# Another order for the blocks of TensorE's, ScalarE's and VectorE's queues in a fused attention and expert kernel

**Trace summary.** The page is one execution under the profiler, slowest core; times in us unless marked ns, Lnnn a source line. Parts: engine busy times, 40 slices in busy tenths (PEclk is TensorE's granted clock), DMA queues, the critical chain, the costliest instruction groups (busy, mean ns, idle before and its releaser), DMA issues.

```text
span 2195.8 us, 46876 instructions
## 1 busy us (share of the span) xinstructions
PE 2117.7 (96%) x16008; PEld 1683.6 (77%) x16008; DVE 1657.7 (75%) x3785; ACT 1532.2 (70%) x4693; POOL 1337.9 (61%) x1957
## 2 busy tenths in 40 slices
PE   5989999999999999999999999999999999999897
PEld 4767788777777777877787787787778778777685
DVE  6887777777777777777777778777777777777665
ACT  4766777777677677767767777776777767677574
POOL 5656655576564765557656566656755575665654
PEclk8999999999999999999999999999999999999999
DMA  5112111122211221102221032110222112211135
GB/s 188 54 39 75 45 54 59 32 71 77 74 44 33 95 63 64 59 28 85 67 75 44 28 99 64 63 56 26 89 66 75 44 62 65 69 58 47 61 99 159
DMA packets 84251, 145.71 MB, mean 66 GB/s; under 512 B 9776, under 2 KB 62896, under 8 KB 83888
## 3 DMA queue, kind: packets, MB, share of 16 engines
q1 hardware_dynamic: 77872, 125.93, 17.8%
q0 software_dynamic: 6144, 16.79, 2.5%
HBM read 102.05 MB, written 40.63 MB: 65 GB/s over the span
## 4 chain that ended last, share of the span: by engine, by line
PE 85%; DVE 7%; ACT 3%; issue 2%; POOL 2%; DMA 0%; POOLq 0%; DVEq 0%
PE ps_g L679 34%; PE ps_g L777 13%; PE ps_s L754 13%; PE ps_g L768 12%; PE ps_g L741 5%; PE ps_s L757 4%; PE ps_g L785 3%; PE ps_g L706 1%; ACT prob L574 1%; DVE qk_sin L961 1%; DVE neg_max L975 1%; DVE acc L937 1%; ACT prob_t L582 1%; POOL x_dram L507 1%; DVE ss L964 1%
## 5 line engine op out<-in xcount | busy, mean ns | idle before, releaser
L488 POOL TENSOR_TENSOR qk_rot<-qk_cos,qk_sin 128x128 f32<-128x128 f32 x1024 | 474.4, 486 | 705.1 <-DVE qk_sin L961 692.7
L679 PE MATMUL ps_g<-w_qkv,xn_t 128*128 128x384 f32 (+1 forms) x3072 | 612.3, 348 | 7.9 <-DVE k_t L969 5.2
L574 ACT ACTIVATE prob<-ps_s,neg_max 128x256 f32<-128x256 f32 (+3 forms) x1024 | 535.5, 537 | 112.8 <-DVE neg_max L975 112.7
L679 PEld LDWEIGHTS ps_g<-w_qkv,xn_t 128*128 128x128 f32 x3072 | 528.5, 190 | 21.4 <-DVE k_t L969 13.3
L975 DVE TENSOR_REDUCE neg_max<-ps_s 128x2 f32<-128x512 f32 (+3 forms) x512 | 417.6, 819 | 100.2 <-PE ps_s L757 92.6
L560 ACT ACTIVATE qk_sq<-ps_g 128x256 f32<-128x256 f32 x512 | 197.2, 385 | 359.6 <-PE ps_g L679 357.1
L582 ACT ACTIVATE prob_t<-ps_g 128x512 f32<-128x512 f32 (+2 forms) x768 | 378.7, 532 | 81.5 <-PE ps_g L768 74.8
L494 POOL TENSOR_TENSOR rms_inv<-ss,neg_half 128x8 f32<-128x8 f32 x256 | 423.0, 1652 | 0.0
L768 PE MATMUL ps_g<-ident,prob 128*128 128x128 f32 x2560 | 374.7, 276 | 4.5 <-ACT prob L574 2.7
L754 PE MATMUL ps_s<-k_t,q_t 64*128 64x256 f32 (+3 forms) x3072 | 373.8, 348 | 0.0
L499 POOL TENSOR_TENSOR qk_rot<-qk_rot,rms_inv 128x256 f32<-128x256 f32 x512 | 306.9, 621 | 20.1
(11 more groups left out here) (98 smaller groups left out, 2338.0 us busy)
## 6 DMA issues: line engine op xcount, KB each, us to landing
w_tile<-w_dram SPq DMA_DIRECT2D x120, 512.0 KB, 3.6
x_rows_s<-x_dram SPq DMA_DIRECT2D x120, 128.0 KB, 2.1
y_dram<-y_rows_s SPq DMA_DIRECT2D x120, 128.0 KB, 1.7
xin<-in_x SPq DMA_DIRECT2D x16, 512.0 KB, 4.7
out<-acc SPq DMA_DIRECT2D x15, 512.0 KB, 2.9
w_dram<-w_tile SPq DMA_DIRECT2D x8, 512.0 KB, 2.9
x_dram<-xn SPq DMA_DIRECT2D x2, 1920.0 KB, 15.9
y_back<-in_expert_t SPq DMA_DIRECT2D x8, 256.0 KB, 4.4
```

The lines of the kernel that those rows point to most:

```text
L488: r = pool.tensor_tensor(rot[:, :, a, :], cos[:, :, a, :], sin[:, :, 1 - a, :], ALU.add)
L574: r = act.activation(prob[:, n % 2, h, 0:w], ps_s[n % 2][:, h, 0:w], ACT.Exp, bias=neg_max[:, i, h:h + 1], scale=1.0, accum_out=row_sum[:, ...
L679: r = pe.matmul(ps, lhs(a, c), rhs(b, c), start=(c == parts[0] and (a, b) == TERMS[0]), stop=(c == parts[-1] and (a, b) == TERMS[-1]))
```

**Starting point.**

- median of three runs: 2210.46 us (2209.58 to 2212.76)
- the profiled execution's own time: 2197.97 us
- its span: 2195.8 us
- its granted TensorE clock, share of full speed: 0.993
- TensorE (PE) busy: 2117.7 us, 96%
- VectorE (DVE) busy: 1657.7 us, 75%
- ScalarE (ACT) busy: 1532.2 us, 70%
- GpSimd (POOL) busy: 1337.9 us, 61%
- chain that ended last, by engine: PE 85%; DVE 7%; ACT 3%; issue 2%; POOL 2%

**Computes.**

```python
xn = layernorm(x)
q, k, v = split(xn @ wqkv.T)               # 16 heads of 64
q, k = rope(rmsnorm(q, q_norm_w)), rope(rmsnorm(k, k_norm_w))
attn = softmax(where(causal, q @ k.T * 64 ** -0.5, -inf)) @ v
chosen = argmax(xn @ gate_w.T)             # one of 8 experts
out = x + attn @ wo.T + xn + xn @ expert_w[chosen].T
```

**Patch.** The blocks of `unit(u)` in the queues of TensorE, ScalarE and VectorE stand in another order, and `uses(u)` gives out the banks to match. The blocks themselves are the same, and so are the queues of GpSimd and of the DMAs. On TensorE the transposes of the sorted rows come first, the first expert and the projection stand ahead of the fourth scores, and the next unit's first scores come two blocks of queries, keys and values after the transposes of queries and keys, not three.

```diff
--- before.py
+++ after.py
@@ -294,31 +294,31 @@
 
             found = []
             tiles = sorted_tiles(u)
+            found += [f"xs{i}" for i in tiles[0:2]]
             if live(u + 1):
                 found += ["qkv3"]
             if live(u - 1):
                 found += ["inv", "o"]
             if live(u):
-                found += ["pt0.0"]
-            found += [f"xs{i}" for i in tiles[0:2]]
-            if live(u):
-                found += ["pt1.0", "pt1.1"]
+                found += ["pt0.0", "pt1.0", "pt1.1"]
+            found += [f"ex{i}" for i in tiles[0:1]] + [f"xs{i}" for i in tiles[2:3]]
             if turns_x(u):
                 found += ["xt0", "xt1"]
-            found += [f"ex{i}" for i in tiles[0:1]] + [f"xs{i}" for i in tiles[2:3]]
             if projection(u):
                 found += ["proj"]
+            found += [f"ex{i}" for i in tiles[1:3]]
             if live(u):
                 found += ["pt2.0", "pt2.1"]
             if live(u + 1):
                 found += ["kt", "qt"]
-            found += [f"ex{i}" for i in tiles[1:3]]
             if ranks_in(u) is not None:
                 found += ["rank"]
+            if live(u + 2):
+                found += ["qkv0", "qkv1"]
             if live(u):
                 found += ["pt3.0"]
             if live(u + 2):
-                found += ["qkv0", "qkv1", "qkv2"]
+                found += ["qkv2"]
             return tuple(found)
 
         @lru_cache(None)
@@ -609,42 +609,41 @@
 
             def unit(u):
                 tiles = sorted_tiles(u)
-                if live(u + 1):
-                    take_qkv(u + 1, 3)
                 if live(u):
                     softmax(u, 0)
-                if live(u - 1):
-                    take_inverse(u - 1)
-                if live(u):
-                    softmax(u, 1)
-                    take_pt(u, 0)
                 for i in tiles[0:2]:
                     take_xs(u, i)
                 if live(u - 1):
-                    take_o(u - 1)
-                if live(u):
+                    take_inverse(u - 1)
+                if live(u + 1):
+                    take_qkv(u + 1, 3)
+                if live(u):
+                    softmax(u, 1)
+                    take_pt(u, 0)
+                    take_pt(u, 1)
                     softmax(u, 2)
-                    take_pt(u, 1)
                 if turns_x(u):
                     take_xt(batch_of(u) + 1)
                 for i in tiles[0:1]:
                     take_ys(u, i)
                 for i in tiles[2:3]:
                     take_xs(u, i)
-                if live(u):
-                    softmax(u, 3)
+                for i in tiles[1:3]:
+                    take_ys(u, i)
+                if live(u - 1):
+                    take_o(u - 1)
+                if live(u):
                     take_pt(u, 2)
                 if live(u + 1):
                     take_qk(u + 1)
-                for i in tiles[1:3]:
-                    take_ys(u, i)
+                if live(u):
+                    softmax(u, 3)
                 if live(u + 2):
                     take_qkv(u + 2, 0)
                     take_qkv(u + 2, 1)
+                    take_qkv(u + 2, 2)
                 if live(u):
                     take_pt(u, 3)
-                if live(u + 2):
-                    take_qkv(u + 2, 2)
 
             def high_weights(n):
                 dst, src = tuple(weight_chunks())[n]
@@ -788,46 +787,46 @@
 
             def unit(u):
                 tiles = sorted_tiles(u)
+                for i in tiles[0:2]:
+                    transpose_xs(u, i)
+                if live(u):
+                    scores(u, 1)
                 if live(u + 1):
                     qkv(u + 1, 3)
-                if live(u):
-                    scores(u, 1)
                 if live(u - 1):
                     transpose_inverse(u - 1)
                     values(u - 1)
                 if live(u):
                     transpose_probs(u, 0)
                     scores(u, 2)
-                for i in tiles[0:2]:
-                    transpose_xs(u, i)
-                if live(u):
                     transpose_probs(u, 1)
-                if turns_x(u):
-                    transpose_xn(batch_of(u) + 1)
-                if live(u):
-                    scores(u, 3)
                 for i in tiles[0:1]:
                     expert(u, i)
                 for i in tiles[2:3]:
                     transpose_xs(u, i)
+                if turns_x(u):
+                    transpose_xn(batch_of(u) + 1)
                 if projection(u):
                     project(u)
+                if live(u):
+                    scores(u, 3)
+                for i in tiles[1:3]:
+                    expert(u, i)
                 if live(u):
                     transpose_probs(u, 2)
                 if live(u + 1):
                     transpose_qk(u + 1)
-                for i in tiles[1:3]:
-                    expert(u, i)
                 if ranks_in(u) is not None:
                     ranks(u)
-                if live(u):
-                    transpose_probs(u, 3)
                 if live(u + 2):
                     qkv(u + 2, 0)
                     qkv(u + 2, 1)
-                    qkv(u + 2, 2)
                 if live(u + 1):
                     scores(u + 1, 0)
+                if live(u):
+                    transpose_probs(u, 3)
+                if live(u + 2):
+                    qkv(u + 2, 2)
 
             pe.wait_ge(s_masks_pe, 1)
             transpose_xn(0)
@@ -1003,55 +1002,55 @@
 
             def unit(u):
                 tiles = sorted_tiles(u)
+                for i in tiles[0:2]:
+                    take_xs(u, i)
                 if live(u):
                     row_max(u, 1)
-                if live(u) and pair_of(u) == START_PAIR:
-                    start_rows(batch_of(u))
                 if live(u + 1):
                     rope_products(u + 1, 3)
-                if live(u + 1) and pair_of(u) == CHOOSE_PAIR:
-                    choose(batch_of(u) + 1)
                 if live(u - 1):
                     normalise_o(u - 1)
-                if live(u):
-                    row_max(u, 2)
-                for i in tiles[0:2]:
-                    take_xs(u, i)
-                if live(u - 1):
-                    take_o(u - 1)
-                if live(u) and batch_of(u) + 1 < B and pair_of(u) == STATS_PAIR:
-                    row_stats(batch_of(u) + 1)
-                if live(u):
-                    row_max(u, 3)
-                if turns_x(u):
-                    take_xt(batch_of(u) + 1)
                 if live(u) and batch_of(u) + 1 < B and pair_of(u) == NORM_PAIR:
                     normalise_x(batch_of(u) + 1)
-                if 0 <= u < E:
-                    split_weights(u)
+                if live(u):
+                    row_max(u, 2)
                 if slots_in(u) is not None:
                     find_slots(slots_in(u))
                 for i in tiles[2:3]:
                     take_xs(u, i)
+                if live(u) and batch_of(u) + 1 < B and pair_of(u) == STATS_PAIR:
+                    row_stats(batch_of(u) + 1)
+                if turns_x(u):
+                    take_xt(batch_of(u) + 1)
+                if live(u + 1) and pair_of(u) == CHOOSE_PAIR:
+                    choose(batch_of(u) + 1)
                 if projection(u):
                     take_projection(u)
-                if ranks_in(u) is not None:
-                    take_rank(u)
-                if live(u + 1):
-                    take_qk(u + 1)
-                if live(u + 2):
-                    rope_products(u + 2, 0)
-                    rope_products(u + 2, 1)
                 b = added_in(u)
                 if b is not None:
                     for rows in row_parts(b):
                         add_experts(b, rows)
+                if live(u - 1):
+                    take_o(u - 1)
+                if live(u) and pair_of(u) == START_PAIR:
+                    start_rows(batch_of(u))
+                if live(u):
+                    row_max(u, 3)
+                if live(u + 1):
+                    take_qk(u + 1)
+                if ranks_in(u) is not None:
+                    take_rank(u)
+                if live(u):
+                    invert_sums(u)
+                if live(u + 2):
+                    rope_products(u + 2, 0)
+                    rope_products(u + 2, 1)
+                if live(u + 1):
+                    row_max(u + 1, 0)
+                if 0 <= u < E:
+                    split_weights(u)
                 if live(u + 2):
                     rope_products(u + 2, 2)
-                if live(u):
-                    invert_sums(u)
-                if live(u + 1):
-                    row_max(u + 1, 0)
 
             def low_weights(n):
                 dst, src = tuple(weight_chunks())[n]
```

More of the change, by code:

```diff
@@ L611, in unit @@
                 tiles = sorted_tiles(u)
+                if live(u):
+                    softmax(u, 0)
```

(48 more changed lines are left out.)

**Predicted.** The prediction took TensorE to bound the kernel: 2210.5 us, minus 9 for the inverted sums, minus 4 for the projection's bank, plus 5 for new waits, gives 2202 us, with a range of 2187 to 2230 us.

**After the run.** The edit saved 2.7% of the run time.

| | before | after |
|---|---|---|
| median, us | 2211.3 | 2151.17 (2150.26 to 2151.36) |
| ratio, 95% interval | | 0.9728 [0.9711, 0.9744] |
| traced execution: time, span, us | 2197.97, 2195.8 | 2150.26, 2148.1 |
| TensorE busy, instructions | 2117.7 us, x16008 | 2090.9 us, x16008 |
| TensorE's share of the chain that ended last | 85% | 94% |

The change takes 60.1 us off the median, seven times the forecast of 8.5 us. The spans of the two traces differ by 47.7 us only: the traced execution of before was 13 us faster than its median. A second trace of the kernel before, taken with the experiments, has a span of 2204.7 us; where it is used it is called the second trace of before.

The account below looks back on a forecast made before the run.

Parts of the forecast that it names:

- TensorE bounds the kernel, and the change can only remove or add idle time: Between 100 and 2100 us TensorE is busy 1962 of 2000 us; all its instructions stay, so only idle time can change.
- 9 us for the inverted sums: TensorE's wait for inverted row sums: asked for one 1.2 us projection block later, about 9 of 14.3 us should go.
- 4 us for the projection's bank: TensorE's wait for the bank the projection holds: released sooner, so 4 of 15.2 us should go.
- the single 5.3 us wait: The longest of TensorE's recorded waits for the inverted row sums, which the prediction left in place.
- 5.2 us and less for the rest: TensorE's recorded waits other than those for inverted sums, projection's bank and rotated queries and keys: 5.2 us and less.
- Row statistics, choice and slot finding still stand ahead of the projection's addition: Work still ahead of the projection's addition, given as limiting the saving on its bank to 4 of 15.2 us.
- I charge 5 us for new waits in units with extra work of VectorE: In units with extra VectorE work the 0.3 us spare before the next first scores is gone: 5 us added.
- 0.3 us to spare, so an ordinary unit keeps TensorE full: Next unit's first scores follow after 3.3 us, queries' second part is ready after 2.98: 0.3 us spare instead of 1.7.
- The strongest way to the other side: ScalarE's and VectorE's in-order queues bring queries 0.5 us later; 0.2 us wait in 128 units adds 26 us: 2228 us.

**Why the prediction was wrong.**

The main cause of the 60.1 us: in the old order VectorE's occasional blocks stood in front of what TensorE needed next (the projection's addition, which frees a PSUM bank; the inversion of the softmax sums; the fourth row maximum), and those units ran longer. The new order gives these blocks room. Of the 59.1 us by which the stretch between the first and the last unit's transposes of inverted sums became shorter, 47.7 lie in units with the splitting of the weights, row statistics, choice, slots or experts' rows; an ordinary unit fell by 0.07 us, from 16.15 to 16.08.

What the parts are worth was measured by taking each back alone:

| taken back or done alone | us | against |
|---|---|---|
| eight occasional blocks of VectorE at their old places among the repeating ones | +17.8 | the changed kernel |
| fourth scores ahead of expert and projection, with their row maximum and softmax | +14.6 | the changed kernel |
| the next unit's first scores behind all three blocks of queries, keys and values | +7.0 | the changed kernel |
| VectorE's end of the unit in the old order | +121.9 | the changed kernel |
| three occasional blocks moved in the old order | -7.7 | the kernel before |

The first four are differences of medians from different sets of executions, in which the kernel before took 2208.9 to 2211.3 us; measured against the kernel before of its own set, each is 1 to 2.5 us larger.

The first three were not taken back together, so they need not add up, and the fourth shows that they can't: TensorE's new order with VectorE's old end of a unit is 62.9 us slower than the kernel before. That the gain lies in the units with occasional blocks is measured. How much of the 60.1 us the first two rows cover together was not measured, and what the rest owes to TensorE asking for the inverted sums one block later, to VectorE making them sooner, to ScalarE's order or to the new turn of the PSUM banks was not taken apart and stays open.

Point by point:

- "TensorE bounds the kernel, and the change can only remove or add idle time": right of the work. The 16,008 matmuls are the same, and TensorE's share of the chain that ended last rose from 85% to 94%. But the recorded busy time was read as fixed, and it is not, as the next point shows.
- The step that failed is the size of the gain: 9 us for the inverted sums and 4 us for the projection's bank, taken out of the list of recorded waits (14.3 and 15.2 us). These entries fell to 0.3 and 1.8 us, 27.4 us in all, of which 4.1 us came back under another name in the unit of the single 5.3 us wait; so leaving that one out of the forecast was sound. And the list holds only part of the time that TensorE lost. Within the kernel before, a unit with experts' rows took 16.88 us against 16.15 for an ordinary one, 0.73 us more, where the list has 0.57. A unit with row statistics took 16.77 us, 0.62 us more, and the list has nothing there: TensorE is counted as busy throughout. Over the whole trace, 26.8 of the 47.7 us of span were busy time of the same matmuls. The Trainium skill says in "Perfetto Trace Analysis", section "Tensor Engine Instruction (MATMUL, LD_WEIGHTS)", that a TensorE instruction's reported end is worked out from its size and is not observed. The traces fit that, with 16,008 matmuls at 2117.7 and at 2090.9 us; that it is the whole reason why the list comes out short is not shown.
- "5.2 us and less for the rest" of the recorded waits: a misreading. There is also one wait of 9.3 us for the first normalised rows, at the start of the kernel. It is 9.3 us after the change too and bears on nothing in the forecast.
- "Row statistics, choice and slot finding still stand ahead of the projection's addition", hence 4 of 15.2 us: true of the order, wrong as a reason. What counts is how much work TensorE has meanwhile that doesn't need the addition. In the new order the thirteen slot operations start right behind the third row maximum, while TensorE is at the expert and has the projection and the fourth scores still to come, and the wait fell from 0.93 to 0.15 us. With the fourth scores put back ahead of the projection it was 1.05 us again. The three blocks named are not all either: 6.6 of the 15.2 us lay in units 3 to 6, where the splitting of the weights stood ahead of that addition, and the change moved it to the end of the unit.
- "I charge 5 us for new waits in units with extra work of VectorE": too small for the new waits and swamped by what the same units gained. The first scores now wait 9.6 us for the second part of the queries, all of it in units in which GpSimd gathers experts' rows; the units with the splitting of the weights, row statistics, choice, slots or added experts' rows became 47.7 us shorter.
- "0.3 us to spare, so an ordinary unit keeps TensorE full": right; such units took 16.08 us against 16.15. With the spare widened by putting the first scores last, the 9.6 us of waits went away and the kernel was still 7.0 us slower.
- The strongest way to the other side, queries late by 0.5 us in every unit for 26 us, did not happen. What would have made the change slower was another pairing: with the third rotary products and the inversion ahead of the next unit's first row maximum on VectorE, an ordinary unit took 16.94 us and the kernel 2273.0 us. VectorE's queue is worked off in order. The Trainium skill says so in "PSUM — Partial Sum Buffer", section "Engine vs sequencer instructions": the queues of ScalarE, VectorE and GpSimd are strict first in, first out. The trace agrees: the row maximum started 3.8 us after the start of the last matmuls of its scores, behind products whose input was not there yet; in the changed kernel it is 1.4 us.

**What to carry to other kernels.**

Where a pipelined loop is bound by one engine, measure the length of each iteration from start to start of the same instruction and compare iterations with and without the occasional work: here that shows, in the trace of before alone, 0.73 us lost in a unit where the list of waits had 0.57, and 0.62 us in one where it had nothing. Put occasional blocks of a helper engine where the bounding engine has the most work ahead that doesn't need the helper's next result, and if there is no such place, make one by moving the bounding engine's independent blocks together. Reorder all in-order queues as one: the same TensorE order was worth 60 us less or 63 us more with two orders of VectorE's last few blocks.

**What the runs showed of the hardware.**

ScalarE can stand still for about 1 us with its input ready, in one execution and not in another of the same program. The copies ahead of the keys' copy, and that copy itself, in a unit where GpSimd issues four gathers of experts' rows, before:

```profile
1346.99 0.87 ACT L582 ACTIVATE prob_t<-ps_g 128x384 f32<-128x384 f32 x2 [0.43 <-PE ps_g L768]
1347.76 0.60 ACT L568 ACTIVATE k_t<-ps_g 128x512 fp32r<-128x512 f32 x1
```

The same in a second traced execution of the kernel before, from 1350.43:

```profile
1350.43 1.05 ACT L582 ACTIVATE prob_t<-ps_g 128x384 f32<-128x384 f32 x2 [0.45 <-PE ps_g L768]
1352.43 0.60 ACT L568 ACTIVATE k_t<-ps_g 128x512 fp32r<-128x512 f32 x1 [0.95 <-PE ps_g L741]
```

The keys' copy is put down to TensorE, 0.95 us after ScalarE had finished, though TensorE's transposes ran as in the first trace. In the trace after the change the stall sits one instruction earlier in this unit, and the profile names no releaser in this core:

```profile
1310.02 0.49 ACT L582 ACTIVATE prob_t<-ps_g 128x384 f32<-128x384 f32 x1 [1.10 <-PE ps_g L767]
1311.48 0.49 ACT L582 ACTIVATE prob_t<-ps_g 128x384 f32<-128x384 f32 x1 [0.97 <-remote]
1312.21 0.60 ACT L568 ACTIVATE k_t<-ps_g 128x512 fp32r<-128x512 f32 x1 [0.24 <-remote]
```

It goes with 1.2 us more in each of six such units of the second trace of before (18.78 against 17.58 us), about 7 of the 8.9 us between the two spans of the same kernel, and the changed kernel pays it too (18.6 us). In the 3 us around it the core moved 191 GB/s in the second trace of before (from 1350) and 273 GB/s after the change (from 1310), but the first trace of before moved 219 GB/s (from 1347) and shows no stall. What causes it stays open. It accounts for most of the difference between the two traces; that it is also why the first traced execution lay 13 us under the median is likely, but no trace of the other executions shows it.
